# Spectral convolution of a decoder layer: one sequence per PSUM bank, real and imaginary rows stacked

### Which function is being tuned?

```python
# x: (32, 64, 128)
def conv(x):
    u = layernorm(x, gamma, beta)
    residual = u * param_D
    Lambda = -exp(Lambda_real) + 1j * exp(Lambda_imag)          # 64 values
    C = (C_real + 1j * C_imag) * (exp(Lambda) - 1.0) / Lambda   # (128, 64)
    K = einsum('dn,nl->dl', C, exp(Lambda[:, None] * arange(64))).real
    u_f = rfft(swapaxes(u, 1, 2), n=128)
    K_f = rfft(K, n=128)
    y = irfft(u_f * K_f, n=128)[..., :64]
    return swapaxes(y, 1, 2) + residual
x = layernorm(x + conv(x))
x = layernorm(x + cross_attention(x, ctx))
x = layernorm(x + experts(x))
```

### What was edited?

The forward matrix becomes one 64-row matrix `dft` = [cos | im] (kept twice, for partitions 0 to 63 and 64 to 127). Each of the two sequences of a tile is multiplied by it alone, and its real and imaginary rows stand stacked in a bank of its own. The kernel's spectrum is stacked in the same way, as `ker_a` and `ker_b` (three matmuls and 384 columns in place of four and 512). The four products of a group go one pair for each part of the spectrum. The subtraction and the addition of GpSimd (`spectrum`) are gone: their signs and sums are in the inverse matrices `inv_a` and `inv_b` (128 rows, 64 columns), and TensorE sums in PSUM, in four matmuls with 64 output rows where there were two with 128. The table of constants that is loaded second shrinks from 1120 to 736 columns, and some small buffers of later stages move out of it.

```diff
--- before.py
+++ after.py
@@ -61,12 +61,13 @@
     t["halfpi"] = np.tile(np.repeat([0.0, np.pi / 2], S), (P, 1))
     half = np.arange(P) < NS
     t["w_signs"] = np.stack([half * 1.0, -(~half * 1.0), -(half * 1.0), -(~half * 1.0)], 1)
-    two = lambda m: np.kron(np.eye(2), m)
     twice = np.where(l == 0, 1.0, 2.0)[:, None] / n
-    t["dft_re"], t["dft_im"] = two(cos), two(im)
-    t["inv_re"], t["inv_im"] = two(cos.T * twice), two(im.T * twice)
-    for name, m in (("ker_re", cos), ("ker_im", -sin), ("ker_re_s", np.where(l[None, :] == 0, alt, cos))):
-        t[name] = np.concatenate([np.tile(m, 2), 0 * np.tile(m, 2)])
+    two = lambda m: np.concatenate([m, m])
+    t["dft"] = two(np.concatenate([cos, im], 1))
+    inv_re, inv_im = cos.T * twice, im.T * twice
+    t["inv_a"], t["inv_b"] = np.concatenate([inv_re, -inv_re]), np.concatenate([inv_im, inv_im])
+    for name, m in (("ker_a", (cos, -sin)), ("ker_b", (-sin, np.where(l[None, :] == 0, alt, cos)))):
+        t[name] = np.concatenate([np.concatenate(m, 1), np.zeros((S, 2 * S))])
     q = np.arange(P) % S
     t["upto"] = np.concatenate([np.tile((l[:, None] <= l[None, :]) * 1.0, 2), np.zeros((S, 2 * S))])
     t["causal"] = np.where(l[None, :] <= q[:, None], 0.0, MASKED)
@@ -140,8 +141,8 @@
         c_nat, c_t, ang, turns, trig, gamma, beta, mp, kt, kg, kb = (next(first) for _ in range(11))
         mag, powers = mp[:, 0:S], mp[:, S:P]
         kern_t, kern_gamma, kern_beta = kt[0:S, :], kg[0:S, :], kb[0:S, :]
-        kf = att_d[:, 11 * P:15 * P].rearrange("p (a d) -> p a d", a=4)
-        from_beta = kf[:, 3, :]
+        kf = att_d[:, 11 * P:14 * P].rearrange("p (a d) -> p a d", a=3)
+        from_beta = kf[:, 2, :]
         v_sl = [sb(f"v{s}", [P, H, DK]) for s in range(2)]
         mask_u8 = v_sl[1][:, :, :].rearrange("p h d -> p (h d)")[:, 0:B * S // 4].bitcast(U8)
...
@@ -417,12 +418,6 @@
                 pool.wait_ge(dve_k, 31)
                 tt(x_sb[:, tiles(c), :], x_sb[:, tiles(c), :], over(from_beta, [P, TPG, D], 1), ALU.add).then_inc(pool_xb, 1)
-            def spectrum(c):
-
-                for i, op in enumerate((ALU.subtract, ALU.add)):
-                    pool.wait_ge(dve_z, 4 * c + 2 * i + 2)
-                    tt(zt[c % 2][:, 2 * i, :], zt[c % 2][:, 2 * i, :], zt[c % 2][:, 2 * i + 1, :], op).then_inc(pool_z, 1)
-
             def x1_bias(c):
                 pool.wait_ge(act_x1, c + 1)
@@ -431,15 +426,11 @@
             for c in range(NG):
                 rstd(c, dve_stat1, pool_c, pool_r1)
             plus_beta(0)
-            spectrum(0)
             plus_beta(1)
-            spectrum(1)
             plus_beta(2)
             rstd(0, dve_stat2, pool_c2, pool_r2)
-            spectrum(2)
             plus_beta(3)
             rstd(1, dve_stat2, pool_c2, pool_r2)
-            spectrum(3)
             rstd(2, dve_stat2, pool_c2, pool_r2)
             pool.wait_ge(act_wvhi, 1)
             tt(wv_lo, wv_nat, f32(wv_hi), ALU.subtract).then_inc(pool_wvlo, 1)
@@ -782,7 +773,7 @@
             link(tt(kern_beta, kern_t, beta[0:S, :], ALU.mult))
             x_stats(2)
             dve.wait_ge(pe_k, 3)
-            link(nc.vector.tensor_copy(kf[:, :, :].rearrange("p a d -> p (a d)"), bank(1)[:, 0:4 * P]))
+            link(nc.vector.tensor_copy(kf[:, :, :].rearrange("p a d -> p (a d)"), bank(1)[:, 0:3 * P]))
             assert count.n == 31
             def plus_x(c):
@@ -803,9 +794,10 @@
                 dve.wait_ge(pe_dft, c + 1)
                 if c >= 2:
                     dve.wait_ge(pe_y, c - 1)
-                for i, (u_part, k_part) in enumerate(((0, 0), (1, 1), (0, 1), (1, 2))):
-                    tt(zt[c % 2][:, i, :].rearrange("p (j d) -> p j d", j=TPG), bank(2 + 2 * (c % 2) + u_part).rearrange("p (j d) -> p j d", j=TPG),
-                       over(kf[:, k_part, :], [P, TPG, D], 1), ALU.mult).then_inc(dve_z, 1)
+                for i in range(2):
+                    for a in range(2):
+                        tt(zt[c % 2][:, 2 * a + i, :].rearrange("p (j d) -> p j d", j=TPG), bank(2 + 2 * (c % 2) + a).rearrange("p (j d) -> p j d", j=TPG),
+                           over(kf[:, i, :], [P, TPG, D], 1), ALU.mult).then_inc(dve_z, 1)
             x_stats(3)
             product(0)
@@ -1094,7 +1086,7 @@
             mm(bank(0)[0:S, P:2 * P], powers, c_t, start=True, stop=True).then_inc(pe_k, 1)
             pe.wait_ge(dve_k, 30)
             pe.wait_ge(in_dft, 16)
-            for i, name in enumerate(("ker_re", "ker_im", "ker_re_s", "upto")):
+            for i, name in enumerate(("ker_a", "ker_b", "upto")):
                 last = mm(bank(1)[:, i * P:(i + 1) * P], con(name, S), kern_beta if name == "upto" else kern_gamma, start=True, stop=True)
             last.then_inc(pe_k, 1)
@@ -1102,17 +1094,19 @@
                 if c >= 2:
                     pe.wait_ge(dve_s1, NG + 2 * (c - 2) + 1)
-                pe.wait_ge(pool_z, 2 * c + 1)
-                mm(bank(6 + c % 2), con("inv_re"), zt[c % 2][:, 0, :], start=True, stop=False)
-                pe.wait_ge(pool_z, 2 * c + 2)
-                mm(bank(6 + c % 2), con("inv_im"), zt[c % 2][:, 2, :], start=False, stop=True).then_inc(pe_y, 1)
+                for i, name in enumerate(("inv_a", "inv_b")):
+                    pe.wait_ge(dve_z, 4 * c + 2 * i + 2)
+                    for a in range(2):
+                        last = mm(bank(6 + c % 2)[a * S:(a + 1) * S, :], con(name), zt[c % 2][:, 2 * a + i, :], start=i == 0, stop=i == 1)
+                last.then_inc(pe_y, 1)
             def transform(c):
                 pe.wait_ge(act_xn, c + 1)
                 if c >= 2:
                     pe.wait_ge(dve_z, 4 * (c - 1))
-                for i, name in enumerate(("dft_re", "dft_im")):
-                    last = mm(bank(2 + 2 * (c % 2) + i), con(name), u_sb[:, tiles(c), :].rearrange("p j d -> p (j d)"), start=True, stop=True)
+                for a in range(2):
+                    rows = slice(a * S, (a + 1) * S)
+                    last = mm(bank(2 + 2 * (c % 2) + a), con("dft")[rows, :], u_sb[rows, tiles(c), :].rearrange("p j d -> p (j d)"), start=True, stop=True)
                 last.then_inc(pe_dft, 1)
             def weights_transposed():
```

More of the change, by code:

```diff
@@ L183, in decoder @@
         ctxt = [sb(f"ctxt{s}", [P, P]) for s in range(ATT_SLOTS)]
-        late = cst[:, const_cols["dft_re"][0]:]
+        late = cst[:, const_cols["dft"][0]:]
         res = bank(7)[:, P:2 * P]
-        x2_sl = [late[:, (2 + s) * D:(3 + s) * D] for s in range(2)]
-        stat = [late[:, 4 * D + s * 4 * H:4 * D + (s + 1) * 4 * H].rearrange("p (n h) -> p n h", n=4) for s in range(ATT_SLOTS)]
+        x2_sl = [late[:, s * D:(s + 1) * D] for s in range(2)]
+        stat = [late[:, 2 * D + s * 4 * H:2 * D + (s + 1) * 4 * H].rearrange("p (n h) -> p n h", n=4) for s in range(ATT_SLOTS)]
         lnst = [sb(f"lnst{s}", [P, 12]) for s in range(2)]
@@ L199, in decoder @@
         n_e, n_g = TPG * E, TPG * G
-        r_more = sb("r_more", [P, 2 * n_g + 8 * TPG])
+        r_more = sb("r_more", [P, 10 * n_g + 8 * TPG + 3 * n_e // 2])
         u_room, wo_room = (a[:, :, :].rearrange("p j d -> p (j d)") for a in (u_sb[:, NT // 2:, :], wo_sb))
@@ L223, in decoder @@
         four = Routing(TPG, [u_room[:, i * n_e:(i + 1) * n_e] for i in range(8)],
-                       [late[:, 6 * D + i * n_g:6 * D + (i + 1) * n_g] for i in range(8)] + [r_more[:, i * n_g:(i + 1) * n_g] for i in range(2)],
-                       r_more[:, 2 * n_g:], r_1_sb[:, :, :], late[:, 0:3 * n_e // 2])
+                       [r_more[:, i * n_g:(i + 1) * n_g] for i in range(10)],
+                       r_more[:, 10 * n_g:10 * n_g + 8 * TPG], r_1_sb[:, :, :], r_more[:, 10 * n_g + 8 * TPG:])
         eight = Routing(2 * TPG, [a[:, i * 2 * n_e:(i + 1) * 2 * n_e] for a in (u_room, wo_room) for i in range(4)],
@@ L238, in decoder @@
         pool_init, dve_k, act_k, pe_k, pool_xb, pool_c, act_xn, dve_stat1, pool_r1, pe_dft = sems("pool_init dve_k act_k pe_k pool_xb pool_c act_xn dve_stat1 pool_r1 pe_dft")
-        dve_z, pool_z, pe_y, dve_s1, dve_stat2, pool_c2, pool_r2, act_x1, pool_x1b, pe_wt = sems("dve_z pool_z pe_y dve_s1 dve_stat2 pool_c2 pool_r2 act_x1 pool_x1b pe_wt")
+        dve_z, pe_y, dve_s1, dve_stat2, pool_c2, pool_r2, act_x1, pool_x1b, pe_wt = sems("dve_z pe_y dve_s1 dve_stat2 pool_c2 pool_r2 act_x1 pool_x1b pe_wt")
         act_wt, pe_g, act_ghi, dve_glo, pe_gb, act_gb, pe_x1t, act_x1hi, dve_x1lo = sems("act_wt pe_g act_ghi dve_glo pe_gb act_gb pe_x1t act_x1hi dve_x1lo")
```

### What does the profiler show before the change?

The page is one execution under the profiler, slowest core; times in us unless marked ns, Lnnn a source line. Parts: engine busy times, 40 slices in busy tenths (PEclk is TensorE's granted clock), DMA queues, the critical chain, the costliest instruction groups (busy, mean ns, idle before and its releaser), DMA issues.

```text
span 407.9 us, 9343 instructions
## 1 busy us (share of the span) xinstructions
PE 351.7 (86%) x3665; PEld 285.1 (70%) x3665; DVE 302.1 (74%) x649; ACT 219.8 (54%) x450; POOL 238.1 (58%) x266
## 2 busy tenths in 40 slices
PE   0499787999999999898998969989679879999991
PEld 0355576899999889798897959767346456776760
DVE  3879767667666778978879765685898968888951
ACT  3445547453555635345253655756374667686761
POOL 0499827463636647155251665586555667897891
PEclk9999699999999999999999979999798989999997
DMA  3992000000000000000000000000000000000000
GB/s 75 336 290 56 7 8 8 8 8 4 8 8 8 8 3 15 2 8 2 3 2 2 2 2 2 2 1 2 0 1 0 2 19 8 2 27 0 2 27 26
DMA packets 11853, 10.12 MB, mean 25 GB/s; under 512 B 1401, under 2 KB 10402, under 8 KB 11810
## 3 DMA queue, kind: packets, MB, share of 16 engines
q1 hardware_dynamic: 11810, 9.53, 8.2%
HBM read 8.48 MB, written 1.05 MB: 23 GB/s over the span
## 4 chain that ended last, share of the span: by engine, by line
PE 48%; DVE 28%; POOL 9%; ACT 7%; issue 5%; DMA 1%; SPq 1%; DVEq 0%; ACTq 0%; POOLq 0%
PE psum L1084 6%; PE psum L1085 6%; PE psum L1086 6%; PE psum L1368 5%; PE psum L1328 5%; POOL att_a L523 3%; PE psum L1221 3%; DVE cst L1012 3%; DVE cst L1066 3%; PE psum L1223 3%; PE psum L1222 3%; PE psum L1245 2%; PE psum L1336 2%; DVE att_a L1064 2%; PE psum L1379 2%
## 5 line engine op out<-in xcount | busy, mean ns | idle before, releaser
L486 POOL TENSOR_TENSOR parts<-nat,parts 128x512 fp32r<-128x512 f32 x48 | 61.9, 1302 | 19.1 <-ACT parts L639 13.7
L1084 PE MATMUL psum<-parts 128*128 128x256 f32 (+1 forms) x160 | 52.7, 329 | 9.6 <-DVE att_d L998 6.2
L617 ACT ACTIVATE att_d<-psum 128x512 f32<-128x512 f32 x63 | 37.7, 598 | 29.0 <-PE psum L1086 28.2
L1086 PE MATMUL psum<-parts 128*128 128x256 f32 (+1 forms) x160 | 49.9, 312 | 0.0
L1085 PE MATMUL psum<-parts 128*128 128x256 f32 (+1 forms) x160 | 49.9, 312 | 0.0
L956 DVE TENSOR_TENSOR att_d<-psum,att_d 128x512 f32<-128x512 f32 x55 | 37.9, 690 | 15.6 <-ACT att_d L617 15.4
L506 POOL TENSOR_TENSOR lnst<-lnst,eps 128x1 f32<-128x1 f32 x16 | 3.1, 192 | 74.5 <-DVE lnst L1033 74.5
L1221 PE MATMUL psum<-parts 128*128 128x512 f32 x72 | 40.0, 555 | 4.4 <-DVE att_d L932 2.8
L523 POOL TENSOR_TENSOR att_a<-att_a,cst 128x1024 f32<-128x1024 f32 x16 | 30.5, 1909 | 22.3 <-DVE cst L1066 22.3
L676 ACT ACTIVATE att_b<-psum 128x1024 f32<-128x1024 f32 x16 | 16.4, 1025 | 46.2 <-PE psum L1336 46.2
L1084 PEld LDWEIGHTS psum<-parts 128*128 128x128 f32 x160 | 31.6, 197 | 13.5 <-DVE att_d L998 9.0
(11 more groups left out here) (251 smaller groups left out, 915.9 us busy)
## 6 DMA issues: line engine op xcount, KB each, us to landing
x_sb<-x SPq DMA_DIRECT2D x4, 256.0 KB, 7.1
ctx<-ctx SPq DMA_DIRECT2D x16, 64.0 KB, 1.8
out<-att_d SPq DMA_DIRECT2D x4, 256.0 KB, 2.3
cst<-consts SPq DMA_DIRECT2D x1, 560.0 KB, 7.5
att_a<-L_xattn_Wq SPq DMA_DIRECT2D x1, 512.0 KB
att_a<-L_xattn_Wkv SPq DMA_DIRECT2D x1, 512.0 KB
att_c<-L_xattn_Wkv SPq DMA_DIRECT2D x1, 512.0 KB, 6.9
bv_b<-L_xattn_bkv SPq DMA_DIRECT2D x1, 512.0 KB, 8.0
```

Of the source, the lines that this page charges most:

```text
L486: tt(in_lo[c % 3], inner_sl[c % IN_SLOTS], f32(in_hi[c % IN_SLOTS]), ALU.subtract).then_inc(pool_inlo, 1)
L617: activation(relu_sl[c % 3], bank(h_bank(g, c)), ACT.Relu).then_inc(act_relu, 1)
L1084: mm(out, w[0], v[0], start=True, stop=False)
L1086: return mm(out, w[0], v[1], start=False, stop=True)
```

### How fast was the old version?

| | before |
|---|---|
| time, median of 3 runs | 411.67 us (410.69 to 412.04) |
| profiled execution, its own time | 409.71 us |
| span of the profiled execution | 407.9 us |
| granted TensorE clock, mean | 0.961 |
| PE busy | 351.7 us (86%) |
| DVE busy | 302.1 us (74%) |
| POOL busy | 238.1 us (58%) |
| ACT busy | 219.8 us (54%) |
| chain that ended last | PE 48%, DVE 28%, POOL 9%, ACT 7%, issue 5% |

### What was expected?

Between 16 and 47 us the prediction took one thread through all engines, closing with GpSimd's split of the value weights, as the bound; 1.2 + 0.6 + 0.2 = 2.0 us earlier gave 409.6 us, range 407.4 to 411.9.

### What happened to the run time?

The edit saved 0.97% of the run time.

| | before | after |
|---|---|---|
| time, median | 411.51 us (410.69 to 412.04, 4 runs) | 407.67 us (405.91 to 408.23, 4 runs) |
| ratio to before | | 0.9903 (0.988 to 0.9926) |
| span of the profiled execution | 407.9 us | 406.4 us |
| its own time | 409.71 us | 408.23 us |
| PE busy | 351.7 us | 348.2 us |

What follows compares the result with a forecast made beforehand.

Steps and rivals of the forecast that it cites:

- The claim that GpSimd's additions cost through VectorE: VectorE's split of the weight product: without GpSimd's sums its first pair falls from 2.51 to about 1.3 us, gaining 1.2.
- The kernel's spectrum, 0.6 us: Kernel's spectrum on TensorE: six matmul instructions for eight give 0.5 us, a shorter copy 0.1.
- The exchange on TensorE, 0.2 us: Back, transform, product and back again: +0.5, -0.6, 0 and +0.5 us, less a 0.6 us wait; 0.2 us gained.
- a ratio of 0.64: Narrow matmuls overlapping in pairs: a forward transform falls from 1.72 to 1.1 us, an inverse takes 2.2 for 1.72.
- a wait of TensorE for GpSimd's sums: In front of a back (inverse) in the convolution: a wait counted at 0.6 us on this stretch would be gone.
- from there the work is the same and should keep the lead: From the attention's start on: unchanged work should keep the lead of 2.0 us.

### Why the prediction fell short by almost half

The forecast was 2.0 us less, by a start of the attention that comes 2.0 us earlier. The medians fell by 3.84 us, from 411.51 to 407.67 (ratio 0.9903, 0.988 to 0.9926).

**The main cause of the gain is the one forecast: the attention starts 2.3 us earlier**, at 44.52 us for 46.84. Against an execution of the kernel before whose attention opened at as low a clock, the lead is 2.4 us at the second transposition of the context (a mark for the end of the attention's opening, some 12 us in) and 2.4 at the end of the kernel. With the start alone put back by 2.4 us, by one more operation of GpSimd in front of it, the changed kernel lost 1.55 us by the medians, and 2.0 of the 2.4 were still there at the last transposition of the context, at 231 us.

**The claim that GpSimd's additions cost through VectorE: right.** VectorE's two subtractions for the weight product were to fall from 2.51 to about 1.3 us, a gain of 1.2, as GpSimd's bias addition would run earlier. It ended at 32.5 us for 36.7, and the subtractions take 1.26 us. The convolution works on four groups, and VectorE's lead grows from 0.96 to 2.31 us between its residual additions for the second and the third of them, which stand on either side of the subtractions. With GpSimd's additions put back on data that nobody reads, the bias addition was beside the subtractions again, these took 2.34 us and the attention began at 46.89 us; 1.08 us of that delay is theirs, and 1.29 arose where TensorE was granted 0.52 to 0.62 of its clock, which may be chance. This fits the Trainium skill, page "SBUF — State Buffer", section "Who interferes with whom": a VectorE instruction with two inputs in SBUF contends with a GpSimd instruction that reads SBUF. The two subtractions read both inputs from SBUF, and the page's rule and the trace (2.51 and 1.26 us, and 1.71 and 1.27 for the bias addition) agree.

**The kernel's spectrum, 0.6 us: right.** Six matmul instructions and a copy of 384 columns for eight and 512 put VectorE 0.54 us ahead at the first group's residual addition.

**The exchange on TensorE, 0.2 us: near by two errors that cancel.** The step counted that narrow matmuls overlap at a ratio of 0.64, taken from the 64-row products over 128 columns. Over 512 columns they overlap nearly in full: eight instructions of an inverse in 1.89 us, 0.24 each for 0.43, a ratio of 0.55, and a forward transform in 0.97 us for 1.72. The inverse costs no more than before, where 0.5 us had been added for each of two. The step also took 0.6 us off for a wait of TensorE for GpSimd's sums. The only such wait from 20 us to the start of the attention, in the timeline of the kernel before, is in front of the fourth group's inverse:

```profile
40.22 1.10 PE L1106 MATMUL psum<-maskb,cst 128*128 128x512 f32 x2 [0.60 <-POOL maskb L424]
```

It is not on the chain, which ran through VectorE and GpSimd by then, and TensorE was busy for all of the 10 us from 26 to 36. What was gained is the shorter transform: the lead from the first group to the second grew by 0.42 us for the 0.2 counted; VectorE's own products stood in the way of more. With the sums folded into full-width matmuls instead, an inverse took 3.7 us, the attention began at 51.2 us and the kernel took 414.41 us, slower than before: the narrow layout is what makes the folding pay. The Trainium skill, page "TensorE: Matmul & The Clock Gate", section "Part 3: Packing small matmuls — row/col tiling", says that matmuls on different tiles of the array run at the same time, for a span of little more than one of them; the inverse at 1.89 us, four pairs, for the 1.72 of four single instructions agrees.

**The step that failed is the last: "from there the work is the same and should keep the lead".** The work is the same and its clock is not, and the first comparison had luck in it. The 3.84 us are made up of three parts, of which the forecast had one:

- About 2.4 us are the start. Over 50 runs of the kernel before the mean was 410.8 us, with a granted clock never above 0.965. Of ten runs of the changed kernel five were granted 0.960 to 0.961 and took 408.4 us in the mean, 2.4 less.
- About 0.6 us come with the clock. The other five were granted 0.969 and took 407.2, which makes 407.8 for the mean of all ten and a gain of 3.0 us. In the one trace of such an execution less time is at the half clock (1.2 GHz, for 2.4) in the experts (0.95 granted from 240 us on, for 0.93) and some more in the attention. Why the shift of the start would bring this about in half the runs isn't settled, and the mean clock alone doesn't set the time: the runs of the kernel before at 0.961 spread from 409.56 to 411.83 us.
- The remaining 0.8 us is the luck of few runs: the four of the kernel before had a median 0.7 above the mean of the 50. The changed kernel run again, beside eleven runs of the kernel before, gave a ratio of 0.9935 (0.9912 to 0.9959).

**The clock also hides a cost that both kernels pay.** Ahead of the attention TensorE is idle, 2.61 us before and 3.81 us after, and the products that open it run in part at the half clock (granted 0.79 between 46 and 56 us). With matmuls whose result nobody reads in that gap the opening ran at 1.00, its end came 2.1 to 2.5 us earlier, and the kernel took 405.52 us, 2.4 less. So about as much was left in front of the attention as the change took from there. The Trainium skill, page "TensorE: Matmul & The Clock Gate", section "What's actually happening", says that "the default state is throttled, and activity releases the throttle"; the granted 1.00 with the gap filled and 0.79 without agree.

### What carries over to other kernels?

An operation that stands on no chain can still cost, even by pushing the next one of its engine beside the work of another: look at what another engine did at the same time, and compare the same instruction alone and beside it (1.26 and 2.51 us here). Two matmuls that each use half the array side by side over 512 columns take about the time of one, so work may be split into halves to fold another engine's sums into TensorE; at full width the same folding lost. When a start moves by 2 us in front of a long dense stretch, compare executions whose granted clock is alike there, and try filling TensorE's idle time ahead of it before anything else.

### What was not expected of the hardware?

- Three executions of the unaltered kernel before started the attention at 46.8 to 47.0 us and reached the second transposition of the context 10.9, 11.6 and 11.8 us later; with the gap filled the same stretch took 9.4 us. The half clock on this stretch differs from run to run (0.83 and 0.68 granted between 46 and 56 us in the first and the third) and is worth up to 2.4 us.
- Two executions of the changed kernel with the same start differed by 1.2 us at the last transposition of the context and by 0.6 the other way at the end of the kernel, with the half clock in other places.
- The kernel with the folded full-width sums ran its attention's opening at the full clock (1.00 granted between 46 and 66 us), though TensorE was idle for 1.66 us ahead of it; in front of that it had been busy. Its six runs spread over 6.1 us (409.15 to 415.26) with granted clocks from 0.966 to 0.982: the fastest of them was below the median of the kernel before, although it has the longest convolution of all.
